# Output projection of a cross-attention kernel: w_out stationary, two batches' attention moving

### What does this kernel compute?

```python
q, k, v = heads(x @ w_q), heads(text @ w_k), heads(text @ w_v)
out_text = merge(softmax(q @ k.T / sqrt(32)) @ v)
k_ip, v_ip = heads(ip_h @ w_k_ip), heads(ip_h @ w_v_ip)
out_ip = merge(softmax(q @ k_ip.T / sqrt(32) + mask_ip) @ v_ip)
return (out_text + out_ip) @ w_out + b_out + x
```

### What was edited?

- w_out's 128x128 blocks are stationary, and the attention of two batches (a pair, 512 columns) is moving. A pair has five groups of 15 matmuls, each a full PSUM bank; the result has output columns on partitions and is stored so, and the host transposes it back.
- The bias is one value per partition. VectorE adds accumulator, bias and residual in one scalar_tensor_tensor of 512 elements; GpSimd's bias additions go. x is read in the one layout, by columns.
- The drain takes three pairs (six batches) instead of four batches, in 16 pieces of four or five 3-pass blocks, so that a group can be cut between pieces. The split of attention is still by batch; that of batch 1 is moved ahead to step 8 of the last batch, and those of batches 2 to 7 stand in the drain.
- Residual and result share a room; there are three of them. The last pair is stored by groups.

```diff
+    DRAINED = 3
+    TWO = 2 * S
+    PREPARED = {1: 2, 3: 4, 4: 5, 6: 6, 7: 7}
+    OUT_PIECES = 2 * VALUES_LAG
+    def drained(half_step):
+        blocks = DRAINED * DB * DB
+        at, end = (blocks * n // OUT_PIECES for n in (half_step, half_step + 1))
+        ...
@@ SyncE
-                            load_attention(1, 1)
+                        if last(b) and s == 7:
+                            sp.wait_ge(acc_full, item_number(b, ("q", 3)) + 1)
+                            load_attention(1)
...
+                        if not cur and s == 0:
+                            sp.wait_ge(acc_full, len(SETUP) + ITEMS * B)
+                            load_attention(2)
+                            load_attention(3)
...
@@ GpSimd
-                        if not cur and s in (0, 1, 3, 5, 7):
-                            with_bias((s + 1) // 2, (s + 1) // 2 % 2)
@@ ScalarE
-                        if not cur and s in (2, 4, 6):
-                            attn_leading(s // 2 + 1, (s // 2 + 1) % 2)
+                        if last(b) and s == 8:
+                            attn_leading(1)
+                        if not cur and s == 2:
+                            attn_leading(3)
...
-                        if not cur and s == 0:
-                            attn_leading(1, 1)
+                        if not cur and s in PREPARED:
+                            attn_leading(PREPARED[s])
@@ VectorE
+                        if last(b) and s == 8:
+                            attn_rest(1)
+                        if not cur and s == 2:
+                            attn_rest(3)
...
-                        nc.vector.tensor_tensor(out_sb[odd][:, n, :], out_acc(4 * odd + n), residual(b, odd)[:, n, :],
-                                                ALU.add) \
-                            .then_inc(out_ready, 1)
+                        cols = out_room(pair)[:, :, n, :]
+                        nc.vector.scalar_tensor_tensor(
+                            cols, out_acc(DB * pair + n).rearrange("p (b s) -> p b s", b=2), bias_sb[:, n:n + 1], cols,
+                            ALU.add, ALU.add).then_inc(out_ready, 1)
@@ TensorE
-                def project_out(b, odd, n):
+                def project_out(pair, n, at, end):
...
                     three_passes(
-                        out_acc(g),
-                        lambda part, c: attn((HI, LO)[part], b, odd)[:, c, t * P:(t + 1) * P],
-                        lambda part, c: (wo_hi, wo_lo)[part][c][:, half * HALF:(half + 1) * HALF], DB, out_full)
+                        out_acc(group),
+                        lambda part, c: (wo_hi, wo_lo)[part][c][:, n * P:(n + 1) * P],
+                        lambda part, c: attn((HI, LO)[part], pair)[:, c, :], DB, out_full, at=at, end=end)
...
+                for pair in range(DRAINED, B // 2):
+                    for n in range(DB):
+                        project_out(pair, n, 0, DB)
```

More of the change, by code:

```diff
@@ L40, in first, with last_of, decoupled_cross_attention @@
     return isinstance(b, int) and b == 0
+def last_of(batches):
+    return lambda b: isinstance(b, int) and b == batches - 1
 def started(count):
     return not isinstance(count, int) or count > 0
-def decoupled_cross_attention(nc, x, boxes, w_q, w_k, w_v, w_k_ip, w_v_ip, w_out, b_out, x_cols, ctx_cols, ip_cols,
+def decoupled_cross_attention(nc, x, boxes, w_q, w_k, w_v, w_k_ip, w_v_ip, w_out, b_out, ctx_cols, ip_cols,
                               grid, key_rows, out):
-    B, D = x.shape[0], w_q.shape[1]
-    S = x.shape[2] // D * P
-    DB, CB = x_cols.shape[2], ctx_cols.shape[2]
+    B, D, S = x.shape[0], w_q.shape[1], x.shape[3]
+    DB, CB = x.shape[2], ctx_cols.shape[2]
+    last = last_of(B)
     DH = D // HEADS
@@ L98, in decoupled_cross_attention, with work_of @@
     ]
+    def work_of(b):
+        return WORK_FIRST if first(b) else WORK
     def order_of(work):
@@ L104, in ends_of @@
         return [[[(kind, n) for kind, n, _, end in half if end == BLOCKS[kind]] for half in halves] for halves in work]
[L106 to L111, removed]
+    ITEMS, HI_ITEMS = 2 * CHUNKS + 2 * QB, 2 * CHUNKS
     def order(b):
-        return ORDER_FIRST if first(b) else ORDER
+        return order_of(work_of(b))
     def ends(b):
-        return ENDS_FIRST if first(b) else ENDS
+        return ends_of(work_of(b))
     SCORES_LAG, SHIFTS_LAG, PROBS_LAG, VALUES_LAG = 4, 6, 7, 8
@@ L201, in sweep @@
             period(b, b % turns, b > 0, b < B)
[L203 to L220, removed]
+    DRAINED = 3
+    TWO = 2 * S
+    PREPARED = {1: 2, 3: 4, 4: 5, 6: 6, 7: 7}
+    OUT_PIECES = 2 * VALUES_LAG
+    assert STEPS == 10 and VALUES_LAG == 8 and D // P == DB
+    def drained(half_step):
+        blocks = DRAINED * DB * DB
+        at, end = (blocks * n // OUT_PIECES for n in (half_step, half_step + 1))
+        pieces = []
+        while at < end:
+            upto = min(end, at // DB * DB + DB)
+            pieces.append((at // DB // DB, at // DB % DB, at % DB, upto - at // DB * DB))
+            at = upto
+        return pieces
     attn_dram = nc.dram_tensor("attn_dram", (B, P, CHUNKS, S), F32, kind="Internal").ap()
@@ L241, in decoupled_cross_attention @@
         wq_lo = sb("wq_lo", [P, DB, D], F32R)
-        with nc.sbuf_tensor("bias", [P, CB, D], F32) as bias_rows:
+        with nc.sbuf_tensor("out_k", [P, 2, 2, DB, S], F32) as out_k:
             pass
         wk_hi, wk_lo = sb("wk_hi", [P, CB, D], F32R), sb("wk_lo", [P, CB, D], F32R)
-        with nc.sbuf_tensor("late", [P, 4, QB * D], F32) as late_rows:
+        with nc.sbuf_tensor("late", [P, 2, 2 * DB * S], F32) as late_rows:
             pass
@@ L274, in decoupled_cross_attention @@
         grid_sb = sb("grid_sb", [P, QB, 2])
+        bias_sb = sb("bias_sb", [P, DB])
         ip_scores, ip_shifted = sb("ip_scores", [P, 2, HC, IP]), sb("ip_shifted", [P, 2, HC, IP])
@@ L292, in decoupled_cross_attention, with attn, attn_of, out_room @@
         wo_in_rows, wo_hi, wo_lo = wo_rows(x_in, ctx_in), wo_rows(xT_hi, cT_hi), wo_rows(xT_lo, cT_lo)
[L294 to L305, removed]
-        HI, RAW, LO = range(3)
[L308 to L318, removed]
+        even = [t[:, 0:CHUNKS, 0:TWO] for t in (wq_hi, attn_raw, wk_lo)]
+        late = [wv_lo[:, :, :].rearrange("p n d -> p (n d)")[:, n * DB * TWO:(n + 1) * DB * TWO].rearrange(
+            "p (c q) -> p c q", c=CHUNKS) for n in range(2)]
+        odd = [late[0], late_rows[:, 0, :].rearrange("p (c q) -> p c q", c=CHUNKS), late[1]]
+        HI, RAW, LO = range(3)
+        def attn(part, pair):
+            return (even, odd)[pair % 2][part]
+        def attn_of(part, b):
+            return attn(part, b // 2)[:, :, b % 2 * S:(b % 2 + 1) * S]
+        OUTS = 3
+        out_rooms = [late_rows[:, 1, :].rearrange("p (b n s) -> p b n s", b=2, n=DB), out_k[:, 0, :, :, :],
+                     out_k[:, 1, :, :, :]]
+        def out_room(pair):
+            return out_rooms[pair % OUTS]
         acc = psum("acc", [P, RING, 512])
@@ L327, in ip_blocks, with out_acc @@
             return ip_acc[n][:, 0:B * IP].rearrange("p (b i) -> p b i", i=IP)
[L329 to L338, removed]
+        def out_acc(group):
+            return acc[:, (bank(B - 1, (B - 1) % TURNS, order(B - 1)[-1]) + 1 + group) % RING, :]
         W_ROWS = [(w, hi, lo, r) for w, hi, lo, n in (
@@ L383, in decoupled_cross_attention, with by_columns @@
         wo_in = sem("wo_in")
[L384 to L388, removed]
+        attn_loaded = [sem(f"attn_loaded{i}") for i in range(4)]
+        res_loaded = [sem(f"res_loaded{i}") for i in range(OUTS)]
+        attn_hi_done, attn_split = sem("attn_hi_done"), sem("attn_split")
         out_full, out_ready = sem("out_full"), sem("out_ready")
-        out_saved = [sem(f"out_saved{i}") for i in range(2)]
+        out_saved = [sem(f"out_saved{i}") for i in range(OUTS)]
         def in_blocks(t):
             return t.rearrange("(t p) d -> p t d", p=P)
-        def in_groups(t):
-            return t.rearrange("p (g d) -> p g d", d=HALF)
+        def by_columns(t, pair):
+            return t[2 * pair:2 * pair + 2].rearrange("b p n s -> p b n s")
         with nc.Block() as block:
@@ L458, in period @@
                             sp.wait_ge(acc_full, item_number(b, ("q", 1)) + 1)
-                            load_attention(0, 0)
-                        if last(b) and s == 8:
+                            load_attention(0)
+                        if last(b) and s == 7:
                             sp.wait_ge(acc_full, item_number(b, ("q", 3)) + 1)
-                            load_attention(1, 1)
-                            sp.wait_ge(acc_full, item_number(b, ("k", 2)) + 1)
-                            sp.dma_start(bias_sb, b_out.rearrange("(f d) -> f d", f=2).unsqueeze(0).to_broadcast(
-                                [P, 2, HALF])).then_inc(bias_in, 16)
+                            load_attention(1)
                         if last(b) and s == 9:
```

(206 more changed lines are left out.)

22 lines of the change are left out of this document (5 added, 17 removed).

### What did one profiled run look like?

One profiled execution on the slowest core, in us unless ns is written; L12 is line 12 of the kernel. 1 busy time (PEld: TensorE's weight loads), 2 busy tenths in 40 slices (PEclk: granted clock), 3 DMA queues, 4 the chain that ended last, 5 costly groups with the idle time before them and its releaser, 6 DMA issues.

```text
span 1992.7 us, 45715 instructions
## 1 busy us (share of the span) xinstructions
PE 1970.3 (99%) x16568; PEld 1869.4 (94%) x16568; DVE 1207.4 (61%) x3267; ACT 1207.7 (61%) x4029; POOL 668.3 (34%) x1447
## 2 busy tenths in 40 slices
PE   8999999999999999999999999999999999899999
PEld 8999999999999999999999999999999998899999
DVE  8666666666666666666666666666666666633333
ACT  7666666676666676666666666766666666311111
POOL 0333333333333333333333333333333333333332
PEclk9999999999999999999999999999999999999999
DMA  8867767777776777767777776777767778476665
GB/s 321 183 119 114 118 123 124 122 129 129 127 125 123 123 129 129 125 124 124 124 127 129 128 124 123 125 129 123 124 124 118 115 117 162 153 238 217 230 223 185
DMA packets 174273, 286.43 MB, mean 144 GB/s; under 512 B 22480, under 2 KB 126416, under 8 KB 169968
## 3 DMA queue, kind: packets, MB, share of 16 engines
q1 hardware_dynamic: 173776, 283.46, 70.4%
q10 hardware_dynamic: 288, 0.26, 0.0%
HBM read 113.93 MB, written 43.91 MB: 79 GB/s over the span
## 4 chain that ended last, share of the span: by engine, by line
PE 95%; DVE 1%; ACT 1%; DMA 1%; issue 1%; SPq 0%; ACTq 0%; DVEq 0%
PE acc L973 71%; PE scoresT L1095 7%; PE scores L1080 7%; PE pv L1063 7%; ACT scores L706 1%; DMA stacked<-qk 1%; PE acc L1002 0%; DVE neg_max L881 0%; DMA probsT<-in_key_rows_dram 0%; PE scoresT L1017 0%; DVE wv_lo L802 0%; DMA spare<-in_L_xattn_w_k_ip_dram 0%; PE pv L1002 0%; DVE stacked L934 0%; PE scores L1017 0%
## 5 line engine op out<-in xcount | busy, mean ns | idle before, releaser
L706 ACT ACTIVATE scores<-scores,neg_max 128x248 f32<-128x248 f32 x1280 | 564.0, 441 | 265.9 <-DVE neg_max L881 265.8
L755 ACT ACTIVATE probsT<-scoresT 128x1024 f32<-128x1024 f32 x320 | 332.3, 1038 | 184.5 <-PE scoresT L1095 184.5
L586 POOL TENSOR_TENSOR shift<-neg_max,logs 128x8 f32<-128x8 f32 x320 | 64.6, 202 | 1038.1 <-ACT logs L719 952.2
L881 DVE TENSOR_REDUCE neg_max<-scores 128x4 f32<-128x992 f32 x320 | 377.8, 1181 | 0.0
L973 PE MATMUL acc<-cT_hi,wk_lo 128*128 128x248 f32 (+1 forms) x1304 | 362.1, 278 | 0.0
L973 PE MATMUL acc<-cT_hi,wk_hi 128*128 128x248 f32 x1280 | 358.2, 280 | 0.0
L973 PE MATMUL acc<-cT_lo,wk_hi 128*128 128x248 f32 x1280 | 355.3, 278 | 0.0
L973 PE MATMUL acc<-wv_hi,cT_hi 128*128 128x320 f32 x1024 | 320.2, 313 | 0.5 <-DVE wv_lo L802 0.4
L973 PE MATMUL acc<-wv_lo,cT_hi 128*128 128x320 f32 x1024 | 315.9, 309 | 0.0
L973 PE MATMUL acc<-wv_hi,cT_lo 128*128 128x320 f32 x1024 | 315.8, 308 | 0.0
L706 ACT ACTIVATION_READ_ACCUMULATOR scores<-scores,neg_max 128x1 f32 x1280 | 264.4, 207 | 0.0
(11 more groups left out here) (130 smaller groups left out, 4107.2 us busy)
## 6 DMA issues: line engine op xcount, KB each, us to landing
stacked<-qk SPq DMA_DIRECT2D x480, 256.0 KB, 5.8
ctx_in<-in_ctx_cols_dram SPq DMA_DIRECT2D x32, 1024.0 KB, 8.5
x_in<-in_x_cols_dram SPq DMA_DIRECT2D x32, 640.0 KB, 10.2
attn_dram<-attnT SPq DMA_DIRECT2D x160, 128.0 KB, 4.1
late<-attn_dram SPq DMA_DIRECT2D x30, 640.0 KB, 7.1
late<-in_x_dram SPq DMA_DIRECT2D x30, 640.0 KB, 5.0
out_dram<-x_in SPq DMA_DIRECT2D x16, 640.0 KB, 6.2
out_dram<-ctx_in SPq DMA_DIRECT2D x15, 640.0 KB, 5.9
```

What stands on the lines that cost most here:

```text
L586: nc.gpsimd.tensor_tensor(shift[:, r, :, :], neg_max[:, r, :, :], logs[:, r, :, :], ALU.subtract).then_inc(shift_step, 1)
L706: ins = nc.scalar.activation(scores[:, h, 0:TEXT], scores[:, h, 0:TEXT], ACT.Exp, bias=neg_max[:, r, 0, h:h + 1], accum_out=sums[:, r, 0, ...
L755: nc.scalar.activation(probsT[:, probs_slot(g), t, :, :], scoresT[:, :, :], ACT.Exp).then_inc(probsT_done, 1)
L881: nc.vector.tensor_reduce(neg_max[:, r, 0, :], scores[:, :, 0:TEXT], AX.X, ALU.max, negate=True).then_inc(max_done, 1)
```

### What were the times without the change?

| | before |
|---|---|
| median of 3 runs | 1995.1 us (1994.55 to 1996.02) |
| the profiled execution | 1994.8 us, span 1992.7 us |
| TensorE busy (matmul) | 1970.3 us, 99% |
| VectorE, ScalarE, GpSimd busy | 1207.4, 1207.7, 668.3 us |
| TensorE busy in 1690 to 1720 us | 27.34 of 30 us |
| TensorE busy in 1720 to 1750 us | 25.90 of 30 us |
| TensorE busy in 1750 to 1950 us | 200 of 200 us |
| chain that ended last | PE 95%, of it the projections' line L973 71% |

### Did it help?

Run time went down by 0.99%.

| | before | after |
|---|---|---|
| median | 1995.56 us (4 runs, 1994.55 to 1996.53) | 1975.89 us (4 runs, 1975.39 to 1976.38) |
| profiled execution's span | 1992.7 us | 1973.6 us |
| TensorE matmuls in the page | 16568 | 15848 |
| GpSimd busy | 668.3 us | 573.5 us |

The ratio is 0.9901, with a 95% interval of 0.9884 to 0.9919: 19.7 us faster by the medians, 19.1 us by the spans. The 720 matmuls fewer are 1920 - 1200, as the change says.

A forecast was written before the change was run, and what follows sets the result against it. The prediction took TensorE to bound the kernel everywhere and summed 1995.1 - 9.3 (fixed cost) - 6 (drain) + 2 (ScalarE block) + 0.3 (last eviction) = 1982 us, with 8 chances in 10 for 1975 to 1989.

The forecast's parts named there:

- Fixed cost per matmul: Output projection: 1200 matmuls of 512 columns at 227 ns instead of 1920 of 320 at 146.8 ns, 9.3 us less.
- Drain: TensorE's softmax waits there: 6 of 8.2 us back, through 51 us of matmuls for 35 and no GpSimd bias additions.
- A block of 2 us on ScalarE: Around the drain: second batch's attention needed one step after its load is issued, so ScalarE may block, costing 2 us.
- The rival: Drain: extra attention splits cause four more 4.1 us waits, none won back, 2002.5 us; any slower result given 0.05.
- The last eviction: End of the kernel: it grows from 0.49 us to about 0.8, adding 0.3 us.

### Why the prediction came out right, and where it was too cautious

The main causes of the 19.7 us are two. The output projection's 1920 matmuls became 1200 for the same columns, which saves 9.6 us of fixed cost; and the drain, the last softmax that TensorE fills with output projection, gives back 8.9 us, because GpSimd's bias additions, which had held VectorE and through it TensorE, are gone from it (leaving them out of the old kernel alone saved 8.8 us). Forecast were 1982 us and a range of 1975 to 1989; measured were 1975.89 us.

- **Fixed cost per matmul, 9.3 us forecast.** Right. From 146.8 ns for 320 columns and 120 ns for 256 the forecast took 0.42 ns a column and 13 ns that do not depend on the width, and 227 ns for 512; measured were 226.9 ns, and 281.9 - 272.3 = 9.6 us. With each wide matmul cut into two of 256 columns, and so twice the matmuls and weight loads for the same columns, the kernel took 1991.09 us, 15.2 us more, at 120.1 ns each.
- **Drain, 6 of 8.2 us of waits forecast.** The direction was right and the size too small: 8.9 us came back. Of the 8.2 us of waits 6.7 are gone; the remaining wait of 1.5 us, which the forecast had counted in, lies ahead of the drain and is in both kernels. The forecast left out what follows a wait: after TensorE's 4 us of idling the granted clock of before was 0.66 on average over 5 us, and 15 matmuls took 3.73 us instead of 2.20; with the scores ahead of them that is 1.8 us. The two make 8.5 of the 8.9 us.
- **Why the drain gains.** The forecast named two reasons together, more TensorE work to hide behind (51 us for 35) and the end of GpSimd's additions. The second is enough by itself. With the additions left out of the old kernel (the bias is then not added at all), and nothing added to its drain, it took 1986.66 us, 8.8 us less, and its drain without the projection's matmuls 9.6 us, against 18.1 before and 9.2 after the change. With two pairs in the drain of the new kernel, 34 us of work, it took 1977.87 us, only 2.0 us more. With the additions put back into the new kernel it took 1980.17 us, 4.3 us more and not 8.8. So more TensorE work may have hidden part of them too; those additions were also shorter (2.32 us instead of 2.95) and stood at other steps, and this part is open. The forecast's mechanism was also not quite the one that the trace shows: it had the additions stand in GpSimd's own queue ahead of the shifts, while in the trace the shifts were ready and VectorE was held while it worked on them, a split for 3.81 us instead of 1.48, four casts for 3.65 us instead of 1.25, under GpSimd's additions of 2.95 us and more. The Trainium skill, page "SBUF — State Buffer", section "SBUF: two separate sides", says that VectorE and GpSimd share a pair of ports as an exclusive lock: a VectorE instruction in a 2-port mode, or one with two SBUF inputs against a GpSimd instruction that reads SBUF, and the GpSimd instruction shut each other out, and the first to start has the pair to its end. This case agrees for the splits, which have two SBUF inputs: one that began at 1695.48 us ended at 1699.41 us, 1.35 us behind the end of GpSimd's addition at 1698.06, and takes 1.48 us by itself. The casts were held as well: GpSimd's two additions end at 1724.00 us, and of the four casts that had begun at 1721.45 us the first, 2.70 us long, ends at 1724.15 us, while the others take 0.29 us each. Whether a cast runs in such a mode the trace does not show.
- **A block of 2 us on ScalarE, because the second batch's attention is wanted one step after its load.** It did not come: ScalarE began that batch's split at 1679.24 us without a wait for the load, and its only wait for a load from 1655 us on, 1.0 us for a later batch, did not reach TensorE. This term was argued from the order of the code, and no row stood for it.
- **The rival, splits in the drain that raise new waits, 2002.5 us.** It did not come either: TensorE does not wait once in the drain of the new kernel, and VectorE's splits take 1.49 us there.
- **The last eviction, 0.3 us.** Right: 0.49 became 0.75 us.

By the spans, the 6 us between 1982 and 1975.9 are the 2 us of the block that was not there, 2.9 us more from the drain, 0.3 us more from the matmuls and 0.8 us at the start of the kernel. The last is not a gain of the change: TensorE's last attention scores ahead of the drain's first matmul start at 1689.46 us before and 1688.65 us after, but at 1689.42 us in the new kernel with the additions put back and at 1689.38 us in that with two pairs in the drain, which run the same code up to there. What makes it is open.

### What carries over to other kernels?

Price a stream of matmuls as columns plus a fixed part for each, both taken from two widths in the trace, and widen the moving side until the PSUM bank is full: for the same columns, and with a weight load for each matmul as here, the count decided. When an engine's instruction of one form has two durations, look for what another engine did in the longer ones before adding work to cover the wait; here taking 2.95 us additions off an engine that was 34% busy was worth nearly as much as the whole new tiling (8.8 and 9.6 us). And count a wait of several microseconds on TensorE with the slower matmuls that follow it.

### What did the runs show of the hardware?

The three widths lie on one line: 120.1 ns for 256 columns, 146.8 for 320 and 226.9 for 512, which is 0.417 ns a column (2.4 GHz, the granted clock being 1.00) and 13.3 ns for each matmul with its weight load. The Trainium skill, page "TensorE: Matmul & The Clock Gate", section "Back-to-back issue gap", gives columns / 2.4 + 2.5 ns for a single matmul by itself at the full clock. An estimate by that for 512 columns is 215.8 ns, and in this kernel's stream of weight loads and matmuls the measurement is 11 ns above it.

At the lower level the fixed part does not show. Behind TensorE's longest wait in the kernel before, ten matmuls of 320 columns lie between these two starts:

```profile
1725.95 0.47 PE L973 MATMUL acc<-xT_lo,wv_lo 128*128 128x320 f32 x1
...
1728.62 0.73 PE L973 MATMUL acc<-cT_hi,wv_lo 128*128 128x320 f32 x2
```

That is 267 ns each, or 0.83 ns a column, which is 1.2 GHz with nothing added.

With the wide matmuls cut in halves only two matmuls in six bring a new block of weights, and the price was still 120 ns, that of the sweep. But a load was issued for every matmul all the same, as many PEld (weight loads) as PE (matmuls) on that run's page:

```profile
PE 1974.9 (99%) x17048; PEld 1874.9 (94%) x17048; DVE 1196.3 (60%) x3219; ACT 1206.8 (61%) x4029; POOL 572.5 (29%) x1415
```

So no run here shows whether the 13.3 ns belong to the matmul or to its load.

GpSimd was held in its turn: two additions that overlapped the stretched split and casts took 7.06 us, where single ones took 2.95. VectorE's evictions, which read PSUM, were not held: one of 320 columns at 1743.20 us took its usual 0.49 us under an addition that ran from 1743.14 to 1746.11 us.
